# Layer 0's feed-forward: experts by slots in 39 tiles instead of one dense product over all hidden rows

### What does this kernel compute?

```python
E, TOPK = (8, 2)
F_MOE = 176
F_SHARED = 704
...
router = xf @ gate_w.T
probs = jax.nn.softmax(router.astype(jnp.float32), axis=1).astype(x.dtype)
top_p, top_i = jax.lax.top_k(probs, TOPK)
combine = jnp.zeros((n, E), dtype=x.dtype).at[jnp.arange(n)[:, None], top_i].set(top_p)
h1 = jnp.einsum('nc,efc->enf', xf, expert_fc1)
h2 = jnp.einsum('nc,efc->enf', xf, expert_fc2)
h = jax.nn.silu(h1) * h2
out_e = jnp.einsum('enf,ecf->enc', h, expert_proj)
y = jnp.einsum('ne,enc->nc', combine, out_e)
s1 = xf @ shared_fc1.T
s2 = xf @ shared_fc2.T
shared = jax.nn.silu(s1) * s2 @ shared_proj.T
y = y + jax.nn.sigmoid(xf @ shared_gate_w.T) * shared
```

### What was edited?

Each row is now worked on by its two experts alone. The steps v are left for the shared expert (704 rows, 6 tiles, so 24 steps instead of 68), of which the last six, those of the last block, run after the experts. The routers of blocks 1 to 3 are computed close together, in steps 2 to 12. After them a product counts how many rows each expert has, and each of the 4096 pairs of row and expert gets a slot; each expert starts at a new tile of 128 slots, so 39 tiles hold every case. GpSimd scatters the normalised rows into their slots in DRAM with 32 indirect transfers (one for each batch and choice). For every tile the queue of SyncE loads its rows (two tiles in one transfer, three buffers of two tiles, 264 KB each), GpSimd gathers the 128 rows of weights of the tile's expert (1216 floats each, 623 KB, six buffers), TensorE turns the rows, makes one up product of 352 columns in two parts, turns the hidden rows and makes the down product, and GpSimd scatters the result into DRAM by pair. At the end four loads bring the pairs back, and VectorE adds them to x. The slots in DRAM are cleared by ten transfers during the attention ahead; the selection matrix and the weights of the experts are no longer loaded there.

```diff
-HID0 = E0 * F0 + FS0
-NF0 = -(-HID0 // P)
+NF0 = -(-FS0 // P)
+FH0 = F0 // 2
+NTOP0 = NB * P * 2
+NT0 = NTOP0 // P + E0 - 1
+NROW0 = NT0 + 1
+N_CLEAR0 = 10
+DX0 = D + 2
+EW0 = KD * 2 * F0 + 2 * D
+NW0 = 6
+L0_WIDE_AT = 43246
...
-            if u == LAST - 1:
-                ffn.pe_turn_combine(0)
...
+            if 3 <= b < 3 + N_CLEAR0:
+                ffn.sp_clear(b - 3)
...
+    weights_t = [late.f32(EW0) for _ in range(NW0)]
+    xe_two = [late.f32(2 * DX0) for _ in range(3)]
+    xe_t = [a[:, i * DX0:(i + 1) * DX0] for a in xe_two for i in range(2)]
+    ye_t = [later.f32(D) for _ in range(6)]
...
+    x_slots = m.dram("l0_slot_inputs", [NROW0 * P, DX0], F32)
+    pairs = m.dram("l0_pair_outputs", [NTOP0, D], F32)
...
+    LATE = NV - NF0
...
+    ROUTE_AT = {1: 2, 2: 5, 3: 8}
...
-    def pe_select(v):
-        blk, f = divmod(v, NF0)
-        if f == 0:
-            pe.wait_ge(*ct_ready.at(blk + 1))
-        if v:
-            pe.wait_ge(*gated.at(v))
-        pe.matmul(sel_bank[0:rows[f]], w.sel[:, f * P:f * P + rows[f]], ct_t[blk % 2], start=True, stop=True).then_inc(*selected.up())
 
...
+        for v in range(3, LATE + 1):
+            if v < LATE:
                 pe_up(v)
-                pe_select(v)
-            if v:
-                pe_down(v - 1)
-            if blk + 1 < NBLK:
-                if f in (4, 5):
-                    pe_turn_x(blk + 1, f - 4)
-                if f == 6:
-                    pe_router(blk + 1)
-                if f == 12:
-                    pe_turn_combine(blk + 1)
+            for blk, r in routing_at(v):
+                if r == 2:
+                    pe_turn_x(blk, 0)
+                    pe_turn_x(blk, 1)
+                if r == 3:
+                    pe_router(blk)
+            if v == ROUTE_AT[3] + 5:
+                pe_rank()
+            pe_down(v - 1)
...
+    def dve_slots():
+        chain, n = m.chain, NB * E0
+        dve.tensor_tensor(rank.rearrange("p (b e) -> p b e", b=NB), rank_bank[:, 0:n].rearrange("p (b e) -> p b e", b=NB),
+                          base.unsqueeze(1).broadcast_to([P, NB, E0]), ALU.add).then_inc(*chain.up())
+        dve.wait_ge(*chain.now())
+        for k in range(2):
+            dve.tensor_tensor(room, eq_all[:, k].rearrange("p b e -> p (b e)"), rank, ALU.mult).then_inc(*chain.up())
             dve.wait_ge(*chain.now())
...
+            dve.tensor_reduce(slot_f, room.rearrange("p (b e) -> p b e", b=NB), AXX, ALU.add).then_inc(*chain.up())
             dve.wait_ge(*chain.now())
...
+            dve.tensor_scalar(slot_t[k], slot_f, 0.0, None, ALU.add).then_inc(*slots_ready.up())
+            dve.wait_ge(*slots_ready.at(k + 1))
+        dve.tensor_reduce(expert, split_cols(cover, NT0), AXX, ALU.add).then_inc(*chain.up())
+        dve.wait_ge(*chain.now())
+        dve.tensor_scalar(row_t, expert, float(P), lane, ALU.mult, ALU.add).then_inc(*slots_ready.up())
...
-        dve.tensor_tensor(h[0:M], h[0:M], up[0:M, BANK:2 * BANK], ALU.mult).then_inc(*up_read.up())
-        dve.wait_ge(*up_read.at(v + 1))
-        dve.wait_ge(*selected.at(v + 1))
-        dve.tensor_tensor(h[0:M], h[0:M], sel_bank[0:M], ALU.mult).then_inc(*gated.up())
...
+    def dve_add_shared(blk):
+        share = cuts(blk)["share"]
         dve.wait_ge(*projected.at(NF0 * (blk + 1)))
...
...
+    def pool_scatter(b, k):
+        pool.indirect_dma_start(out=x_slots[:, :], out_offset=bass.IndirectOffsetOnAxis(ap=slot_t[k][:, b:b + 1], axis=0),
+                                in_=rows_t[:, b, k], in_offset=None, bounds_check=NROW0 * P - 1, oob_is_err=False).then_inc(*scattered[k].up(16))
     def pool_program():
         for blk in range(1, NBLK):
             pool_roots(blk)
...
+        pool.wait_ge(*cleared.at(1 + 16 * N_CLEAR0))
+        pool.wait_ge(*set_ready.at(4))
+        pool.wait_ge(*rows_copied.at(NBLK))
+        for k in range(2):
+            pool.wait_ge(*slots_ready.at(k + 1))
+            for b in range(NB):
+                pool_scatter(b, k)
...
+        def in_of(n):
+            return x_in[n // 2 % 3].at(16 * (n // 6 + 1))
+        def weights_of(n):
+            return w_in[n % NW0 // 2].at(32 * (n // NW0) + 16 * min(2, NT0 - n // 2 * 2))
+        def pe_turn(n):
+            pe.wait_ge(*in_of(n))
+            if n >= 2:
+                pe.wait_ge(*x_kept.at(n - 1))
+            for k in range(KD):
+                last = pe.transpose(x_bank[n % 2][:, k * P:(k + 1) * P], xe_t[n % 6][:, k * P:(k + 1) * P], m.ident)
+            last.then_inc(*turned.up())
+        def pe_tile_up(n):
+            xT, wn = split_cols(xeT_t[n % 2], KD), split_cols(weights_t[n % NW0][:, 0:KD * 2 * F0], KD)
+            pe.wait_ge(*x_kept.at(n + 1))
+            pe.wait_ge(*weights_of(n))
+            if n >= 2:
+                pe.wait_ge(*gates.at(n - 1))
+            else:
+                pe.wait_ge(*gated.at(LATE))
+            for k in range(KD):
+                last = pe.matmul(ups_bank[n % 2][:, 0:2 * F0], xT[:, k], wn[:, k, :], start=(k == 0), stop=(k == KD - 1))
+            last.then_inc(*ups.up())
+        def pe_turn_hidden(n):
+            pe.wait_ge(*gates.at(n + 1))
+            if n >= 2:
+                pe.wait_ge(*h_kept.at(n - 1))
+            for j in range(2):
+                last = pe.transpose(h_bank[n % 2][0:FH0, j * P:(j + 1) * P], he_t[n % 2][:, F0 + j * FH0:F0 + (j + 1) * FH0], m.ident)
+            last.then_inc(*h_turned.up())
+        def pe_tile_down(n):
+            wn = split_cols(weights_t[n % NW0][:, KD * 2 * F0:], 2)
+            pe.wait_ge(*h_kept.at(n + 1))
+            if n >= 2:
+                pe.wait_ge(*y_kept.at(n - 1))
+            else:
+                pe.wait_ge(*x_shared.at(NB - BLK))
+            for j in range(2):
+                last = pe.matmul(down_bank[n % 2][:, 0:D], heT_t[n % 2][:, j * P:(j + 1) * P], wn[0:FH0, j, :], start=(j == 0), stop=(j == 1))
+            last.then_inc(*downed.up())
+        def pe_experts():
+            for n in range(NT0 + 3):
+                if n < NT0:
+                    pe_turn(n)
+                if 1 <= n <= NT0:
+                    pe_tile_up(n - 1)
+                if 2 <= n <= NT0 + 1:
+                    pe_turn_hidden(n - 2)
+                if n >= 3:
+                    pe_tile_down(n - 3)
+            pe_shared_late()
+        def pe_shared_late():
+            pe.wait_ge(*h_kept.at(NT0))
+            pe_up(LATE)
+            pe.wait_ge(*y_kept.at(NT0))
+            for v in range(LATE + 1, NV + 1):
+                if v < NV:
+                    pe_up(v)
+                pe_down(v - 1)
+        def dve_own(n):
+            dve.wait_ge(*in_of(n))
+            dve.tensor_scalar(pair_t[n], xe_t[n % 6][:, D + 1:D + 2], float(NTOP0), None, ALU.add).then_inc(*own_ready.up())
...
+        def dve_fold(blk):
+            g, xs = g_t[blk], m.x_all[:, blk * BLK * D:(blk + 1) * BLK * D].rearrange("p (b d) -> p b d", b=BLK)
+            dve.wait_ge(*g_in[blk].at(16))
+            dve.tensor_tensor(g[:, :, 0], g[:, :, 0], g[:, :, 1], ALU.add).then_inc(*m.chain.up())
+            dve.wait_ge(*m.chain.now())
+            dve.scalar_tensor_tensor(xs, g[:, :, 0], m.gates[:, 4:5], xs, ALU.mult, ALU.add).then_inc(*x_done.up())
+        def dve_experts():
+            for n in range(NT0 + 3):
+                if n < NT0:
+                    dve_own(n)
+                if 1 <= n <= NT0:
+                    dve_tile_gate(n - 1)
+                if 2 <= n <= NT0 + 1:
+                    dve_keep_hidden(n - 2)
+            for v in range(LATE, NV):
+                dve_gate(v)
+                if LATE + 2 <= v < LATE + 2 + NBLK - 1:
+                    dve_fold(v - LATE - 2)
+            dve_add_shared(NBLK - 1)
+            dve_fold(NBLK - 1)
+        def act_keep(n):
+            act.wait_ge(*turned.at(n + 1))
+            if n >= 2:
+                act.wait_ge(*ups.at(n - 1))
+            act.activation(xeT_t[n % 2], x_bank[n % 2][:, 0:D], ACT.Copy).then_inc(*x_kept.up())
+        def act_tile_tanh(n):
+            act.wait_ge(*ups.at(n + 1))
+            if n >= 2:
+                act.wait_ge(*gates.at(n - 1))
+            act.activation(he_t[n % 2][:, 0:F0], ups_bank[n % 2][:, 0:F0], ACT.Tanh, scale=0.5).then_inc(*tanhs.up())
+        def act_store(n):
+            act.wait_ge(*downed.at(n + 1))
+            if n >= 6:
+                act.wait_ge(*y_out[n % 6].at(16 * (n // 6)))
+            act.activation(ye_t[n % 6], down_bank[n % 2][:, 0:D], ACT.Copy, scale=xe_t[n % 6][:, D:D + 1]).then_inc(*y_kept.up())
+        def act_experts():
+            for n in range(NT0 + 3):
+                if n < NT0:
+                    act_keep(n)
+                if 1 <= n <= NT0:
+                    act_tile_tanh(n - 1)
+                if n >= 3:
+                    act_store(n - 3)
+            for v in range(LATE, NV):
+                act_tanh(v)
+        def pool_gather(n):
+            if n >= NW0:
+                pool.wait_ge(*downed.at(n - NW0 + 1))
```

(156 more changed lines are left out.)

218 lines of the change are left out of this document (114 added, 104 removed).

### What does the profiler show before the change?

How to read it: one execution, slowest core, us unless ns; L and a number is a source line. 1 busy time by engine, 2 the same in 40 slices (tenths; PEclk the granted TensorE clock), 3 DMA queues, 4 the chain that set the end, 5 groups by cost and what they waited for, 6 DMA issues and landing times.

```text
span 2227.3 us, 35203 instructions
## 1 busy us (share of the span) xinstructions
PE 1897.9 (85%) x12508; PEld 1268.5 (57%) x12508; DVE 1538.0 (69%) x3622; ACT 909.8 (41%) x2081; POOL 559.7 (25%) x681
## 2 busy tenths in 40 slices
PE   6888889999998587888878777777899999987897
PEld 2444435565555466776757555454677677665444
DVE  8888854454434899999984688874556666665557
ACT  2666651111111266566654455423344344433331
POOL 3222200000000233333323545211123233323330
PEclk8999999999999699899998899979999999999879
DMA  4543212000000433333302353207200000000966
GB/s 100 143 121 63 61 26 81 1 0 1 0 1 3 93 76 77 71 77 72 77 28 66 92 159 103 66 1 233 81 16 32 22 14 3 1 1 3 296 201 276
DMA packets 159965, 157.91 MB, mean 71 GB/s; under 512 B 84120, under 2 KB 138656, under 8 KB 155856
## 3 DMA queue, kind: packets, MB, share of 16 engines
q1 hardware_dynamic: 150480, 146.18, 24.0%
q0 software_dynamic: 6144, 8.82, 1.2%
q10 hardware_dynamic: 3168, 0.66, 0.1%
HBM read 103.14 MB, written 60.82 MB: 74 GB/s over the span
## 4 chain that ended last, share of the span: by engine, by line
PE 55%; DVE 31%; issue 7%; ACT 5%; DMA 1%; POOL 1%; ACTq 0%; DVEq 0%; POOLq 0%; SPq 0%
PE psum L984 11%; PE psum L1004 5%; PE psum L3076 5%; PE psum L3002 3%; PE psum L382 3%; DVE sbuf L535 3%; DVE sbuf L1540 3%; PE psum L3069 2%; DVE sbuf L1547 2%; PE psum L3051 2%; PE psum L345 2%; PE psum L3038 1%; PE psum L1903 1%; PE psum L367 1%; DVE sbuf L1569 1%
## 5 line engine op out<-in xcount | busy, mean ns | idle before, releaser
L984 PE MATMUL psum<-sbuf 128*128 128x512 f32 (+1 forms) x544 | 245.7, 594 | 0.0
L182 POOL TENSOR_TENSOR sbuf<-sbuf 128x1 f32<-128x1 f32 x128 | 72.7, 570 | 651.3 <-DVE sbuf L174 651.0
L3381 ACT ACTIVATE sbuf<-psum,sbuf 128x128 f32<-128x128 f32 x256 | 113.8, 454 | 188.3 <-DVE sbuf L3221 188.3
L535 DVE TENSOR_REDUCE sbuf<-psum 128x2 f32<-128x512 f32 x256 | 164.8, 685 | 31.6 <-PE psum L345 30.5
L1678 ACT ACTIVATE sbuf<-psum 128x512 f32<-128x512 f32 x256 | 139.8, 597 | 105.8 <-PE psum L1404 92.3
L1110 DVE SCALAR_TENSOR_TENSOR sbuf<-sbuf,psum 128x512 f32<-128x512 f32 (+1 forms) x68 | 46.8, 688 | 196.9 <-ACT sbuf L1173 196.9
L1173 ACT ACTIVATE sbuf<-psum 128x512 f32<-128x512 f32 (+1 forms) x68 | 40.7, 598 | 309.0 <-PE psum L984 309.0
L984 PEld LDWEIGHTS psum<-sbuf 128*128 128x128 f32 (+1 forms) x544 | 100.0, 187 | 105.6 <-issue 103.1
L682 ACT ACTIVATE sbuf<-psum 128x1024 f32<-128x1024 f32 x128 | 130.7, 1023 | 42.6 <-PE psum L367 35.8
L1004 PE MATMUL psum<-sbuf 128*128 128x256 f32 (+1 forms) x544 | 129.2, 380 | 0.7 <-DVE sbuf L1115 0.7
L345 PE MATMUL psum<-sbuf 112*128 112x256 bf16 x512 | 105.1, 290 | 22.6 <-DVE sbuf L535 17.1
(11 more groups left out here) (396 smaller groups left out, 4425.4 us busy)
## 6 DMA issues: line engine op xcount, KB each, us to landing
l_pair_outputs<-sbuf SPq DMA_DIRECT2D x24, 512.0 KB, 7.3
sbuf<-in_l_gu_pairs SPq DMA_DIRECT2D x32, 384.0 KB, 12.4
sbuf<-l_pair_outputs SPq DMA_DIRECT2D x16, 768.0 KB, 14.7
sbuf<-l_q_parts SPq DMA_DIRECT2D x16, 384.0 KB
l_q_parts<-sbuf SPq DMA_DIRECT2D x64, 96.0 KB, 2.1
sbuf<-l_q_parts SPq DMA_DIRECT2D x32, 192.0 KB
l_k_parts<-sbuf SPq DMA_DIRECT2D x64, 96.0 KB, 2.0
sbuf<-l_k_parts SPq DMA_DIRECT2D x32, 192.0 KB
```

The source lines that it names most:

```text
L535: dve.tensor_reduce(top3[:, 2 * hp:2 * hp + 2, c], score_bank[v % 2].rearrange("p (j t) -> p j t", j=2), AXX, ALU.max, negate=True).then_i ...
L984: last = pe.matmul(up_bank[v % 2][0:M, n * BANK:(n + 1) * BANK], wn[:, k, fs], xt_t[blk % 2][:, k, :], start=(k == 0), stop=(k == KD - 1))
L3381: last = act.activation(e_t[u % 3][:, j * P:(j + 1) * P], score_bank[:, j * P:(j + 1) * P], ACT.Exp, bias=mt[:, j:j + 1], scale=rq[:, lo + ...
```

### What were the times without the change?

| what | us |
|---|---|
| median of 3 runs | 2223.92 (2222.67 to 2229.87) |
| the profiled execution, its own time | 2228.67 |
| its span | 2227.3 |
| TensorE busy in the whole span | 1897.9 (85%) |
| VectorE busy | 1538.0 (69%) |
| ScalarE busy | 909.8 (41%) |
| GpSimd busy | 559.7 (25%) |
| first down product of layer 0's feed-forward starts | 345.1 |
| its last down product starts | 712.1 |
| all DMA traffic | 157.91 MB, 71 GB/s on average |

### What happened to the run time?

The edit saved 2.8% of the run time.

The changed kernel takes 2161.81 us (median of 4 runs, 2153.66 to 2179.24) where the one before takes 2224.64 us (4 runs). The ratio is 0.9724, with a 95% interval of 0.9662 to 0.9787, so it is about 63 us faster. The profiled execution has a span of 2161.5 us.

A forecast was written before the change was run, and what follows sets the result against it. TensorE was taken as the limit of the rewritten stretch, which would take 87 + 24 + 178 + 36 = 325 us instead of 372, saving 47; with the likeliest time put slightly lower, 2172 us, range 2132 to 2206.

The forecast's parts named there:

- Steps ahead of the experts: Sixteen steps before the expert tiles, 4.95 us each, plus some 8 us for the routers: about 87 us.
- The gap: TensorE idle before the first tile: 32 scatters at 1.0 us, 25 us covered, then first loads; 24 us.
- The tiles: 39 expert tiles limited by three row buffers, 4.35 us each: 170 us, plus 8 for filling and draining.
- The 5 us: Row-load share of the time for two tiles, beside 2.8 and 0.9 us; similar transfer took 4.2 us alone.
- The late block: Six late steps of the shared expert and the folds, after the tiles: 36 us.
- The strongest way to end slower: Gathers of 623 KB a tile crawl on GpSimd's queue, a tile over 5.6 us, about 2232 us; slower: chance 0.04.

### Why was the prediction right, and where it missed?

The forecast was 2172 us within 2132 to 2206 us, and 2161.8 us was measured against 2224.6 before. It added up 325 us for layer 0's feed-forward; the trace has 312, from the third step's up product (step 2) to the first instruction of layer 1. That the two are so near is in part luck: the steps and the gap took 16 us more than forecast and the tiles 28 us less.

**Main cause: the experts are cheaper by tiles than inside the dense product.** The 44 steps that fall away held TensorE for 5.38 us each, 237 us. What stands in their place is a gap of 26.6 us and 39 tiles in 149.7 us. TensorE's products for the tiles take 115 us, so half of what the smaller work saves is lost again to waiting: 26.6 us in the gap and 34.5 us between the tiles. With the experts left out of the changed kernel altogether it took 1980.5 us, 181 us less, and from step 2 to layer 1 its shared expert took 134 us; by this the experts cost 238 us before and 178 us now, and the rewritten stretch 60 us less. In the profiled executions, 65.8 us apart, the attention ahead was 3.9 us shorter and the layers behind 1.9 us. The first of these lies mostly within what the same code varies by between executions (3.5 us).

**Steps ahead of the experts: 87 us forecast, 100.1 measured, missed.** It assumed 4.95 us a step, 0.43 less than the 5.38 of before. A step now takes 5.16 us, only 0.22 less. The row of the selection product that fell away shows 0.38 us, but the product behind it started 0.22 us after it (at 345.12 us before, where the selection product starts at 344.90). Sixteen steps make 82.6 us. The turning of rows and the products of three routers add 8 us, as forecast. What it put at nothing makes the rest: two down products of the first steps (3.5 us), the ranking (0.6), waits (2.6) and small delays (2.7).

**The gap: 24 us forecast, 26.6 measured; the size right, by two errors that cancel.** The forecast had scatters at 1.0 us each with 25 us of steps over them, so 7 us of scatters in the open and 17 for the first loads of rows and weights. The last choice of experts is known in the middle of the steps; then 32 scatters are issued one after the other by GpSimd, 1.28 us from one to the next (0.97 and a pause of 0.30), 41 us in all, and the steps cover the first 20. So 21 us of scatters are in the open, the loads are issued 1.5 us later, and TensorE begins 4.2 us after that. With the routers of the last two blocks moved two and four steps later the first tile began 18.4 us later in the trace, and the kernel took 2188.9 us.

**The tiles: 178 us forecast, 149.7 measured; the mechanism right, its size off.** The forecast was that TensorE would not run the tiles at the rate of its products, since three buffers of two tiles leave one load in the loop. The trace shows the loop: for one pair of tiles 6.99 us pass from turning to turning, made of 2.7 us until the last product ahead of the store, 0.5 for the store, and 3.8 from issue to turning. The forecast had 8.7, of 2.8, 0.9 and 5. The 5 us came from a load that it called of this size, with 4.2 us alone; that load was of 384 KB, where a pair of tiles is 258 KB in the same units, and its median was 3.6 us. The mean over all pairs is 7.7 us, as five loads came so late that TensorE waited 2.9 to 4.4 us for each. A tile's products took 2.49 us rather than 2.8. With six buffers in place of three the tiles took 117 us and the kernel 2127.5 us.

**What the forecast left out: the clock.** The tiles' granted clock was 0.89 on average, and TensorE did part of its products at 1.2 instead of 2.4 GHz. The turning of a tile's rows behind a long wait and its up product (L1294):

```profile
517.84 0.64 PE L1282 MATMUL psum<-sbuf 128*128 128x128 f32 x2 [4.21 <-DMA sbuf<-l_slot_inputs]
518.28 2.55 PE L1294 MATMUL psum<-sbuf 128*128 128x352 f32 x4
```

Behind the gap the first two up products took 2.68 and 2.55 us. Behind each of the five waits of 2.9 to 4.4 us between tiles one took 2.55 or 2.56 us, and behind the twelve of 0.7 to 1.9 us each took 1.35 us. With six buffers the clock was 0.97 and the same products held TensorE 103.7 us instead of 115.2. So about a third of what the deeper buffers won in layer 0 is clock. Beginning the tiles with no gap, after all steps of the shared expert, left it at 0.90: most of the loss comes from the long waits between tiles, and the gap costs the first two tiles.

**The late block: 36 us forecast with the folds, 35.9 measured, right.** Its purpose, to cover the loads of pairs, is fulfilled, but the cover is missing at the other end, where TensorE stands still for 26.6 us. With the block ahead of the experts the stretch from step 2 to layer 1 took 11.3 us less, so the placement is no part of the gain. Its effect on the whole kernel (2145.6 us) can't be told apart from 2161.8 us by the intervals.

**The strongest way to end slower** was that gathers of 623 KB would crawl and a tile cost over 5.6 us. (It gave 2232 us for that; by the forecast's own sum 5.6 us a tile makes about 2225.) They landed after 5.5 us in the median (4.4 to 8.8), and the tiles took 3.8 us each. Without 33 of the 39 gathers the kernel took 2128.8 us, no better than with six row buffers and every gather. So with three buffers they cost time by delaying the rows; what they still cost with six isn't shown.

The Trainium skill ("DMA: Bandwidth & Descriptors", "Anatomy of one DMA") puts a fixed cost of about 2.0 us on a DMA, measured on GpSimd's queue, and the rest by 436 GB/s. For 264 KB (the 258 KB above in units of 1024 bytes) this gives an estimate of 2.6 us. 2.6 us is the shortest landing of a row load here, on SyncE's queue, with three row buffers, with and without the gathers; with six buffers the shortest was 3.9. The same page ("Queues, rings and completion order") says that each DMA engine takes turns between the queues that it has work for. By that rule a row load lands later while a gather is under way, and the trace agrees: 3.6 us in the median with the gathers, 2.7 us without.

### What carries over to other kernels?

When work is cut into short tiles that stream their inputs, count the loop: from the last reader of a buffer, through the load, to its first reader again. If it is longer than the work that the other buffers cover, every pair of tiles waits, and the long waits (here 2.9 us and more) cost a second time in TensorE's clock. Cover for idle time is best put where the trace has a gap, but moved work that fills one gap may open another: here it filled 26.6 us and opened 20.

Compare two traces from the same instruction, and not from the same time or from a window's edge. Here the same code ahead of the change ended up to 3.5 us apart between executions.

### What did the runs show of the hardware?

- A bf16 product of 512 columns shows 0.38 us, and taking it out of each step shortened the step by 0.22 us.
- The stretch behind layer 0, the same code in all these kernels, took from 1498 us (six row buffers) to 1521 us (routers later). Its part from 650 us on had a granted clock of 0.95 in the one and 0.91 in the other, so differences of some ten us between medians need the trace of the changed stretch beside them.
- The DMA engines moved 278 GB/s over 117 us of tiles, busy for 0.84 of the time, with 264 KB row loads, 623 KB gathers and scatters of 1 KB rows in flight together.
- An indirect scatter of 128 rows of 1 KB held GpSimd for 0.97 us, and the next one began 0.30 us later: 1.28 us each.
